# A graph network's later stages: VectorE's units written out, the batch's one-hots made early

## The edit

VectorE's `over_units` gets a flag that writes units 0 to 11 out instead of looping over units 3 to 11 (the other engines keep the loop). The one-hots of the first batch are made at the head of the stage, ahead of the units. `move`, which went over all groups at the end of a pass, becomes `prepare`, which follows each batch, moves on that batch's destinations alone, and makes the one-hots of the batch that follows. The destinations of the groups that are not in the first batch are moved on once at the head.

```diff
-        def over_units(eng, unit, middle, before=BEFORE):
+        def over_units(eng, unit, middle, before=BEFORE, unrolled=False):
-            for u in range(BANKS):
-                unit(u, u, False)
-            with eng.Fori(1, BEFORE // BANKS) as r:
-                for c in range(BANKS):
-                    unit(eng.snap(r * BANKS + c), c, True)
+            for u in range(BEFORE if unrolled else BANKS):
+                unit(u, u % BANKS, u >= BANKS)
+            if not unrolled:
+                with eng.Fori(1, BEFORE // BANKS) as r:
+                    for c in range(BANKS):
+                        unit(eng.snap(r * BANKS + c), c, True)
...
-                    vec.tensor_copy(rel[:, :, :], rel0[:, :, :])
+                    vec.tensor_copy(rel[:, FRONT + KEPT:, :], rel0[:, FRONT + KEPT:, :])
+                    for a, z, w in split:
+                        vec.tensor_scalar(rel[:, 0:FRONT + KEPT, a:z], rel0[:, 0:FRONT + KEPT, a:z], float(w), None,
+                                          ALU.subtract)
                     done(vec.tensor_copy(q_base[:, FRONT:, :], base0[0:1, 1:1 + NQ, :].rearrange("o q g -> o g q")))
+                    for a, z, w in ((0, 2, MOST_W), (2, 3, LEAST_W)):
+                        last = vec.tensor_scalar(q_base[:, FRONT:FRONT + KEPT, a:z], q_base[:, FRONT:FRONT + KEPT, a:z],
+                                                 float(w), float(NODES), ALU.add, ALU.min)
+                    done(last)
+
+                    def make_hots(v, ph=ph):
+                        for a, z, w in split:
+                            last = vec.tensor_tensor(
+                                batch_hot[:, :, a:z, 0:w],
...
+                                ALU.is_equal)
+                        last.then_inc(batch_hot_ready[ph - 1], 1)
+                    MOVES = 7
+                    dve.nop(nofuse=True).then_inc(moved[ph - 1], MOVES)
+                    make_hots(BATCHES - 1)
                     dve.nop(nofuse=True).then_inc(batch_free[ph - 1], 1)
...
                     def batch(v, nb, ph=ph, add_window=add_window, half_place=half_place, half_column=half_column):
-                        dve.wait_ge(batch_free[ph - 1], nb)
-                        for a, z, w in split:
-                            last = vec.tensor_tensor(
-                                batch_hot[:, :, a:z, 0:w],
...
-                        last.then_inc(batch_hot_ready[ph - 1], 1)
                         dve.wait_ge(sums_added[ph - 1], BEFORE * ADDS)
...
-                    def move(j, ph=ph, pack_pairs=pack_pairs):
-                        for a, z, w in split:
-                            vec.tensor_scalar(rel[:, :, a:z], rel[:, :, a:z], float(w), None, ALU.subtract
...
+                    def prepare(v, nb, ph=ph, make_hots=make_hots):
+                        mine = rel[:, bass.ds(v * BATCH, BATCH), :]
                         for a, z, w in split:
+                            vec.tensor_scalar(mine[:, :, a:z], mine[:, :, a:z], float(w), None, ALU.subtract
                                               ).then_inc(moved[ph - 1], 1)
+                        ours = q_base[:, bass.ds(v * BATCH, BATCH), :]
...
+                        first_move = dve.snap(nb * MOVES)
+                        dve.wait_ge(moved[ph - 1], first_move + 4)
+                        pairs_of = pair_f[:, bass.ds(v * HALVES, HALVES), :]
+                        vec.tensor_copy(pairs_of[:, :, 0:ADDS], ours.rearrange("o (h g) q -> o h (g q)", g=UNIT)
+                                        ).then_inc(moved[ph - 1], 1)
...
+                        v_next = dve.value_load(following[0:1, bass.ds(v, 1)], min_val=0, max_val=BATCHES - 1)
+                        dve.wait_ge(batch_free[ph - 1], nb + 1)
+                        make_hots(v_next)
+
+                    def whole(v, nb, batch=batch, prepare=prepare):
+                        batch(v, nb)
+                        prepare(v, nb)
...
-                    over_units(dve, unit, middle)
+                    over_units(dve, unit, middle, unrolled=True)
```

More of the change, by code:

```diff
@@ L1236, in _ @@
                         last.then_inc(y_left, 1)
-                    vec.tensor_copy(rel[:, :, :], rel0[:, :, :])
+                    vec.tensor_copy(rel[:, FRONT + KEPT:, :], rel0[:, FRONT + KEPT:, :])
+                    for a, z, w in split:
+                        vec.tensor_scalar(rel[:, 0:FRONT + KEPT, a:z], rel0[:, 0:FRONT + KEPT, a:z], float(w), None,
+                                          ALU.subtract)
                     done(vec.tensor_copy(q_base[:, FRONT:, :], base0[0:1, 1:1 + NQ, :].rearrange("o q g -> o g q")))
+                    for a, z, w in ((0, 2, MOST_W), (2, 3, LEAST_W)):
[6 more added lines that the diff above has]
+                                batch_hot[:, :, a:z, 0:w],
+                                iota[:TILE, 0:w].unsqueeze(1).unsqueeze(1).to_broadcast([TILE, BATCH, z - a, w]),
+                                rel[:, bass.ds(v * BATCH, BATCH), a:z].unsqueeze(3).to_broadcast([TILE, BATCH, z - a, w]),
+                                ALU.is_equal)
[3 more added lines that the diff above has]
+                    make_hots(BATCHES - 1)
                     dve.nop(nofuse=True).then_inc(batch_free[ph - 1], 1)
@@ L1271, in batch @@
                     def batch(v, nb, ph=ph, add_window=add_window, half_place=half_place, half_column=half_column):
-                        dve.wait_ge(batch_free[ph - 1], nb)
-                        for a, z, w in split:
-                            last = vec.tensor_tensor(
-                                batch_hot[:, :, a:z, 0:w],
-                                iota[:TILE, 0:w].unsqueeze(1).unsqueeze(1).to_broadcast([TILE, BATCH, z - a, w]),
-                                rel[:, bass.ds(v * BATCH, BATCH), a:z].unsqueeze(3).to_broadcast([TILE, BATCH, z - a, w]),
-                                ALU.is_equal)
-                        last.then_inc(batch_hot_ready[ph - 1], 1)
                         dve.wait_ge(sums_added[ph - 1], BEFORE * ADDS)
@@ L1295, in move @@
                                               ).then_inc(moved[ph - 1], 1)
+                        ours = q_base[:, bass.ds(v * BATCH, BATCH), :]
                         for a, z, w in ((0, 2, MOST_W), (2, 3, LEAST_W)):
-                            vec.tensor_scalar(q_base[:, :, a:z], q_base[:, :, a:z], float(w), float(NODES), ALU.add,
+                            vec.tensor_scalar(ours[:, :, a:z], ours[:, :, a:z], float(w), float(NODES), ALU.add,
                                               ALU.min).then_inc(moved[ph - 1], 1)
-                        dve.wait_ge(moved[ph - 1], j * 7 + 4)
@@ new lines, in prepare @@
+                        dve.wait_ge(moved[ph - 1], first_move + 4)
+                        pairs_of = pair_f[:, bass.ds(v * HALVES, HALVES), :]
+                        vec.tensor_copy(pairs_of[:, :, 0:ADDS], ours.rearrange("o (h g) q -> o h (g q)", g=UNIT)
+                                        ).then_inc(moved[ph - 1], 1)
+                        dve.wait_ge(moved[ph - 1], first_move + 5)
+                        sums_of = pair_sum[:, bass.ds(v * HALVES, HALVES), :]
+                        by_pair = pairs_of.rearrange("o h (k two) -> o h k two", two=2)
@@ new lines, in prepare @@
+                        vec.scalar_tensor_tensor(sums_of, by_pair[:, :, :, 1], float(1 << BITS), by_pair[:, :, :, 0],
+                                                 ALU.mult, ALU.add).then_inc(moved[ph - 1], 1)
+                        dve.wait_ge(moved[ph - 1], first_move + 6)
+                        vec.tensor_copy(pair_row[:, bass.ds(v * (HALVES * PAIRS), HALVES * PAIRS)],
+                                        sums_of.rearrange("o h k -> o (h k)")).then_inc(moved[ph - 1], 1)
+                        dve.wait_ge(moved[ph - 1], first_move + 7)
@@ new lines, in prepare, with middle @@
+                        v_next = dve.value_load(following[0:1, bass.ds(v, 1)], min_val=0, max_val=BATCHES - 1)
[4 more added lines that the diff above has]
+                        prepare(v, nb)
+                    def middle(whole=whole):
+                        over_batches(dve, n_pass, whole)
+                    over_units(dve, unit, middle, unrolled=True)
```

## The program it belongs to

```python
def _mean_aggregate(x, src, dst, num_nodes):
    summed = jax.ops.segment_sum(x[src], dst, num_segments=num_nodes)
    deg = jax.ops.segment_sum(jnp.ones((src.shape[0],), x.dtype), dst, num_segments=num_nodes)
    return summed / jnp.maximum(deg, 1.0)[:, None]
...
    return agg @ W_l + b + x @ W_r        # _sage_conv
...
h = jnp.maximum(_layernorm(x, axis=-1), 0.0)
x = x + _L0_gnn_ref(h, edge_index, edge_attr_4, edge_attr_32, ...)
h = jnp.maximum(_layernorm(x, axis=-1), 0.0)
x = x + _L1_gnn_ref(h, edge_index, ...)   # two _sage_conv, relu between them
```

## Baseline

| what | value |
|---|---|
| time, median of 3 runs | 989.02 us (985.1 to 991.38) |
| profiled execution: its own time, span | 986.4 us, 984.7 us |
| mean granted TensorE clock | 0.813 of full speed |
| busy: TensorE, VectorE, ScalarE, GpSimd | 65%, 73%, 63%, 56% |
| chain that ended last: VectorE, issue, VectorE's queue, TensorE | 45%, 22%, 17%, 10% |
| first later stage, units and batch | about 625 to 789 us |
| second later stage, units and batch | about 812 to 970 us |

### Its profile

The page is one execution under the profiler, slowest core; times in us unless marked ns, Lnnn a source line. Parts: engine busy times, 40 slices in busy tenths (PEclk is TensorE's granted clock), DMA queues, the critical chain, the costliest instruction groups (busy, mean ns, idle before and its releaser), DMA issues.

```text
span 984.7 us, 19174 instructions
## 1 busy us (share of the span) xinstructions
PE 642.6 (65%) x3836; PEld 401.7 (41%) x3837; DVE 719.0 (73%) x1942; ACT 622.2 (63%) x1470; POOL 548.0 (56%) x568
## 2 busy tenths in 40 slices
PE   2877788767778877668788777556536177554402
PEld 1644444434444444345444456334315053333402
DVE  5499999999999999999999997732233453223235
ACT  2278788787788787787788533596633129966200
POOL 2577777777777777777777773377100026750000
PEclk9579888999899899998898985786666568967565
DMA  3111111111111111111111110200000001000000
GB/s 108 27 26 26 24 26 25 22 25 25 22 26 25 22 25 25 22 26 25 22 25 28 26 23 5 70 14 14 4 0 1 1 5 23 14 10 0 2 0 17
DMA packets 27943, 21.12 MB, mean 21 GB/s; under 512 B 12490, under 2 KB 26965, under 8 KB 27800
## 3 DMA queue, kind: packets, MB, share of 16 engines
q0 software_dynamic: 16800, 8.64, 5.3%
q1 hardware_dynamic: 9724, 10.17, 4.1%
q10 hardware_dynamic: 1372, 1.82, 0.7%
HBM read 18.96 MB, written 1.61 MB: 21 GB/s over the span
## 4 chain that ended last, share of the span: by engine, by line
DVE 45%; issue 22%; DVEq 17%; PE 10%; ACT 4%; DMA 1%; ACTq 0%; SPq 0%
DVE column_hot L1127 9%; DVE prod L1093 9%; DVE prod L1091 6%; DVEq L1202 5%; DVEq L1228 4%; ACT piece L690 3%; DVE acc L1228 3%; DVE acc_odd L1228 3%; DVE msg L1103 2%; PE psum L867 2%; DVEq L1213 2%; DVE dprod L1065 2%; DVE prod L1089 2%; DVE acc L1058 2%; DVE factors L1074 1%
## 5 line engine op out<-in xcount | busy, mean ns | idle before, releaser
L500 POOL DMA_INDIRECT gath<-table,src_slot x425 | 436.8, 1028 | 154.9 <-issue 125.6
L690 ACT CAST piece<-adjacency 128x1300 bf16 (+1 forms) x150 | 178.3, 1271 | 44.0 <-PE psum L867 43.9
L867 PE MATMUL psum<-piece,parts 125*128 125x260 bf16 x750 | 134.7, 348 | 88.4 <-DVE acc L1228 56.9
L1103 DVE TENSOR_REDUCE msg<-prod 125x240 f32<-125x1920 f32 x85 | 181.8, 2139 | 1.0
L1228 DVE TENSOR_TENSOR acc<-acc,psum 96x20 f32 (+3 forms) x272 | 45.6, 168 | 172.9 <-PE psum L867 80.6
L642 ACT CAST adjacency<-psum 128x500 f32 (+3 forms) x225 | 114.2, 507 | 78.3 <-PE psum L811 78.2
L811 PE MATMUL psum<-column_hot,row_hot 125*128 125x500 bf16 (+1 forms) x375 | 123.1, 397 | 55.5 <-ACT adjacency L642 53.4
L797 PE MATMUL psum<-w,hid 64*125 64x256 f32 x850 | 155.3, 402 | 0.0
L867 PEld LDWEIGHTS psum<-piece,parts 125*128 125x128 bf16 x750 | 85.8, 122 | 136.4 <-ACT piece L690 43.4
L824 PE MATMUL psum<-hot,msg 125*96 125x48 f32 x850 | 95.7, 264 | 68.6 <-DVE acc L1058 43.2
L528 POOL DMA_INDIRECT batch_rows<-table,batch_src x100 | 94.4, 944 | 60.0 <-issue 29.9
(11 more groups left out here) (150 smaller groups left out, 627.9 us busy)
## 6 DMA issues: line engine op xcount, KB each, us to landing
gath<-table,src_slot POOLq DMA_INDIRECT x425
ef<-in_ef_t_dram SPq DMA_DIRECT2D x85, 46.9 KB
ef<-in_ef_t_dram SPq DMA_DIRECT2D x85, 31.2 KB
batch_rows<-table,batch_src POOLq DMA_INDIRECT x100, 2.3
table<-h ACTq DMA_DIRECT2D x3, 390.6 KB
inv_deg<-inv_row SPq DMA_DIRECT2D x1, 1171.9 KB, 7.0
sh_all<-in_sh_dram SPq DMA_DIRECT2D x1, 830.1 KB
x<-in_x_dram SPq DMA_DIRECT2D x1, 390.6 KB
```

The source lines that it names most:

```text
L500: pool.indirect_dma_start(out=gath[r][:, t, :], out_offset=None, in_=tables[0], in_offset=bass.IndirectOffsetOnAxis(ap=src_slot[r][:, t:t ...
L690: nc.scalar.copy(piece[p][:, :, :], adjacency[:, bass.ds(u * UNIT, UNIT), p * PIECE * CW: (p + 1) * PIECE * CW]).then_inc(act_pieces[ph - ...
L867: last = nc.tensor.matmul(applied_ps[c], parts[:, p * PIECE + b, :], piece[p][0:TILE, :, b * CW:(b + 1) * CW], start=(p == 0 and b == 0), ...
L1103: vec.tensor_reduce(msg[s][:, :, 0:SUMS].rearrange("p t (c o) -> p c t o", c=PATHS), prod[:, :, :, :, :], AX_X, ALU.add).then_inc(products ...
```

## Timing with the edit

The edit saved 2.8% of the run time.

| what | before | after |
|---|---|---|
| time, median | 987.06 us (985.08 to 991.38, 4 runs) | 960.63 us (958.77 to 961.65, 4 runs) |
| ratio, 95% interval | 1 | 0.9724 (0.9683 to 0.9765) |
| span of the profiled execution | 984.7 us | 959.9 us |
| mean granted TensorE clock | 0.813 | 0.828 |
| VectorE busy | 719.0 us | 721.5 us |

The account below looks back on a forecast made before the run. VectorE was taken to bound the two later stages. Each was to gain 13.6 us from writing out and lose 2.7 us net to the moved work: 989.0 - 21.8 = 967.2 us, likeliest 967 us, range 958 to 977.

Parts of the forecast that it names:

- VectorE sets the pace of the stages: In the two later stages VectorE was claimed to set the pace; neither ScalarE, 5.93 us a unit, nor TensorE holds it.
- Writing out gives 13.6 us a stage: VectorE's nine looped units, written out, were to go from 9.05 to 7.54 us each, saving 13.6 us a stage.
- The head of the stage pays 1.9 us: Ahead of unit 0: one-hots 1.19 us, moving on kept groups 0.51, two operations on the bases 0.2; 1.9 us added.
- Ahead of the batch 1.19 us goes: Between the looped units and the batch, one set of one-hots was to leave VectorE's path, saving 1.19 us a stage.
- Behind the batch 2.0 us comes: After the batch, another set of one-hots was to add 1.19 us and the load of its number some 0.8 us.
- TensorE's early products give nothing: TensorE's batch products can run early, but VectorE idles 5.49 us on its own loads, so nothing was counted.
- The sum, 967.2 us: Forecast for the whole kernel: 989.0 us less 21.8 us for both later stages.
- The rival: In VectorE's written-out units, straight code runs no quicker; 5.4 us added, kernel 994 us; chance of within 1% 0.08.

## Review

### Why the prediction was nearly right, and where it was not

The main cause of the 26.4 us is the register arithmetic ahead of VectorE's small adds. In the loop the unit's number sits in a register, so the count that an add waits for, and the address of every word of columns, are worked out by an instruction of their own; written out, they are constants. With the units written out but their number kept in a register, the kernel took 992.0 us: the gain was gone, without any loop. Eighteen units, nine in each later stage, went from 9.05 to 7.37 us, 30 us in all. With the writing out alone the kernel took 955.53 us, 30.9 us less than before; with the early one-hots and the per-batch move alone it took 990.92 us, 4.5 us more.

- **VectorE sets the pace of the stages.** This held. Each unit of VectorE's adds that became shorter shortened the stage, and neither ScalarE's casts (5.98 us a unit) nor TensorE, whose products for the units still idled 47.0 us for VectorE's adds, came to hold it at 7.37 us.
- **Writing out gives 13.6 us a stage.** That the looped units would take the written-out pace held; the term was too small, by 1.5 us a stage. It took 7.54 us for a written-out unit from one pair of starts in the profile of before. The starts of written-out units come 7.2 us apart, or 7.5 us where VectorE's queue pauses once for some 0.35 us more; the pair held such a pause, and of the nine intervals in the changed kernel five do. Their mean is 7.37 us: the stage gained 15.1 us. The eight such pairs of starts in the profile of before have a mean of 7.45 us, which would have come nearer.
- **The head of the stage pays 1.9 us.** It paid 1.84 us, though not quite as added up. The two operations on the bases, put at 0.2 us without a row that shows them, took 0.35 us; moving on the kept groups took 0.47 us, not 0.51; and the copy of the destinations, now of fewer groups, took 0.18 us instead of 0.39, which the sum had left out.
- **Ahead of the batch 1.19 us goes.** Only 0.85 us went: without them 8.36 us of idle time stands where there were 2.52 and 5.49 us around 1.19 us of work, so part of the one-hots ran beside the register loads for the batch's first half. The trace of before shows it: the first of these loads begins at 740.0 us, while the one-hots run from 739.75 to 740.94 us. How much of the 0.85 us this explains, no run tested.
- **Behind the batch 2.0 us comes.** Only 1.40 us came, for the same reason: the loads for unit 12 begin at 751.2 us, beside the new one-hots (750.71 to 751.90 us), and the idle time ahead of its first add fell from 3.56 to 2.68 us.
- **TensorE's early products give nothing.** This held: they ended 6 us before VectorE had finished the units, and VectorE's idle time ahead of the batch's first add is issue, its own loads.
- **The sum, 967.2 us.** The time came out at 960.63 us. Some 3 us of the 6.6 are the pace; 0.9 us are the one-hots and the move, forecast at 5.4 us and measured at 4.5; 2 us are the start of the sum, the 989.0 us of three runs, where four gave 987.06. All three misses went the same way. The last 0.7 us is within the spread of the runs.
- **The rival: straight code runs no quicker than a loop, as it is fetched once and never reused.** This fell. The changed kernel is straight code and quicker; and with the units written out but their number in a register the kernel took 992.0 us, against 990.92 us for the loop with the same one-hots. Straight or looped, the pace is that of the register instructions. The rival was not empty: straight code pauses 0.35 us at a time in the trace. The loop pays about as much at its turns, so between the two forms nothing is left. The Trainium skill ("Runtime: NRT & Kernel Launch", section "Instruction fetch mechanics") says that a taken branch to a target outside the fetched window stalls on a fetch, and names this as one reason to write loops out. In the loop of the kernel before the queues that carry instructions moved no packet from 678 to 744 us, so no such fetch shows at its later turns; by the two times just given that reason isn't the one here.

The prediction had no reason for the loop's 9.05 us; it read two paces and trusted that the faster one would carry over. The 1.68 us between them splits, by runs, into 1.05 us for the waits' counts (with only these in registers the kernel took 979.05 us, 8.45 us a unit) and 0.63 us for the addresses of the loads, with the count ahead of a unit's first add.

### What to carry to other kernels

Where an engine's instructions are as short as 0.17 us, count the register instructions between them in its queue. A loop variable that reached every wait and every address cost 1.68 us a unit here, beside 2.5 us of adds (15 of 0.17 us), and constants are had by writing out, even of a few turns. Find the pace of both forms in one profile if the kernel has both, over several units and not one pair. And before work is moved ahead to free another engine, look at whether the wait it is meant to shorten is for that engine at all: here it was for the engine's own loads, and making the one-hots early, with the per-batch move, lost 4.5 us.

### What the runs showed of the hardware

A register instruction on VectorE's queue cost some 0.08 us here, about half of a small add's 0.17 us. Three spacings in the trace of the kernel before show it: adds with one register instruction (ALU_OP) ahead of them start 0.21 us after the previous one (645.68 to 645.89, in a written-out unit), with two 0.29 to 0.30 us, with three 0.37 us. One FUSED_REGOPS stands ahead of every add and is not counted. Whether the wait compares with a constant or a register makes no difference at equal count. In the loop before:

```profile
723.97 0.16 DVE L1228 TENSOR_TENSOR acc<-acc,psum 96x12 f32 x1 [0.20 <-DVE acc_odd L1228]
724.27 0.17 DVE L1228 TENSOR_TENSOR acc_odd<-acc_odd,psum 96x20 f32 x1
724.64 0.17 DVE L1228 TENSOR_TENSOR acc<-acc,psum 96x20 f32 x1 [0.20 <-DVE acc_odd L1228]
```

The add at 724.27, with two register instructions and a count in a register, follows after 0.30 us; the add at 724.64, with three, after 0.37 us; and the written-out adds with two and a constant count, in the changed kernel, after 0.29 to 0.30 us. The Trainium skill ("Vector Engine (DVE) Microarchitecture Reference", section "Instruction fetch and dispatch (NX sequencer)") says that register operations have no fast path on VectorE's sequencer and go through its full dispatch, as every VectorE instruction does; the steps of 0.08 us fit that, and no run here separates the dispatch from the rest of the step.

Straight code and a loop each cost something on this queue, and here the two came out alike. With the units written out and their number in a register, units start 8.81 us apart (707.78 to 716.59), and 9.17 us where one pause falls in; from 677 to 729 us the five pauses lie 128 recorded queue instructions apart. In the loop a whole turn of three units takes 27.07 us (687.28 to 714.35), 0.64 us more than three times 8.81 us. In both stretches the same register instructions stand. That the pauses are code being fetched is not shown; what the traces show is that from 678 to 744 us the queues that carry instructions moved seven packets in the straight code and none in the loop.

The larger part of a written-out unit is still not addition: 3.2 to 3.6 us of its 7.37 us pass ahead of the first add, with five loads of words into registers. A load takes 0.30 us and the register instruction behind it 0.18 us (medians), and the five of unit 12 in the changed kernel start from 751.2 to 753.7 us, some 0.62 us apart. No run here changed their number.
